# First attention: padded keys in place of padded queries, one bank of maxima for four heads

### What does this kernel compute?

```python
scores = jnp.einsum('bhsd,bhtd->bhst', q, k) * ATTN_SCALE     # q, k: rotary, 8 features a head
scores = jnp.where(causal, -jnp.inf, scores)
probs = jax.nn.softmax(scores, axis=-1)
out = jnp.einsum('bhst,bhtd->bhsd', probs, v)
...
x = x + _L0_attn_a_ref(_layernorm(x), ...)
x = x + _L0_ffn_ref(_layernorm(x), ...)
x = x + _L0_attn_b_ref(_layernorm(x), ...)
x = x + _L0_ffn_ref(_layernorm(x), ...)
```

### What does the change do?

The zeros move from the queries to the keys: `KZ` holds for each head its keys on its own partitions, and `QB` the four heads' queries unpadded. A bank of maxima now is one query tile against one key tile for four heads, in one matmul that reads 4 x 128 columns of `KZ`. The row of ones is loaded into `KZ` once by 12 DMAs. The joint reduction and the turn are done for each half of the queries as soon as its banks are done (10 banks, then 26), and the turn's copy becomes an addition of the queries into `QX`, which the second pass reads; the DMAs of the rows go.

```diff
-def max_units():
-    diag = [([(4 * g + a, 4 * g + a, 1) for a in range(4)], (4 * g, 1, 4), (7, 1)) for g in range(2)]
-    full = [([(qt, 0, 4)], (qt, 1, 1), (0, 4)) for qt in range(4, 8)]
-    rest = [([(2, 0, 2), (6, 4, 2)], (2, 4, 2), (4, 2)),
-            ([(3, 0, 2), (7, 4, 2)], (3, 4, 2), (4, 2)),
-            ([(1, 0, 1), (3, 2, 1), (5, 4, 1), (7, 6, 1)], (1, 2, 4), (6, 1))]
-    return diag + full + rest
...
-    first = [[("max", G, j, i) for j in range(9) for i in range(HG)] + [("turn", G, h) for h in range(2)]
-             for G in range(NG)]
+    flow = [x for G in range(NG) for h in range(2)
+            for x in [("max", G, qt, kt) for qt in range(4 * h, 4 * h + 4) for kt in range(qt, -1, -1)] + [("turn", G, h)]]
...
-        QB = [sb(f"QB{i}", [P, HG, S], f32r) for i in range(3)]
-        KX = [sb(f"KX{i}", [P, S], f32r) for i in range(3)]
+        QB = [sb(f"QB{i}", [P, S], f32r) for i in range(3)]
+        KZ = [sb(f"KZ{i}", [P, HG, S], f32r) for i in range(3)]
...
+                        nc.gpsimd.memset(one[:, :].bitcast(f32), 1.0).then_inc(filled, 1)
...
-                sp.dma_start(words(q_dram[:, :, MR].rearrange("g i s -> (g i) s")), words(QB[2][0:U, 0, :])).then_inc(qk_st[0], 16)
+                for G in range(3):
+                    for i in range(HG):
+                        r = slice(GR * i + MR, GR * i + MR + 1)
+                        sp.dma_start(words(KZ[G][r, i, :]), words(one[r, :])).then_inc(one_ld, 16)
...
-                        for qt, kt, n in pieces:
-                            ins = nc.tensor.matmul(o[:, at:at + n * P], QB[G % 3][:, i, qt * P:(qt + 1) * P],
-                                                   KX[G % 3][:, kt * P:(kt + n) * P],
-                                                   start=not masked, stop=not masked or at + n * P == C)
-                            at += n * P
+                        ins = nc.tensor.matmul(o.rearrange("p (i k) -> p i k", k=P), QB[G % 3][:, qt * P:(qt + 1) * P],
+                                               KZ[G % 3][:, :, kt * P:(kt + 1) * P], start=qt != kt, stop=True)
...
-                            pe.wait_ge(nm_ready, G + 1)
+                            pe.wait_ge(nm_ready, 2 * G + h + 1)
...
-                        ins = nc.tensor.matmul(PS[:, 3 + 2 * (t % 2) + r, off:C], KX[G % 3][:, kt * P:(kt + 1) * P],
-                                               QB[G % 3][:, 2 * pair + r, g * C + off:(g + 1) * C], start=True, stop=True)
+                        ins = nc.tensor.matmul(PS[:, 3 + 2 * (t % 2) + r, off:C],
+                                               KZ[G % 3][:, 2 * pair + r, kt * P:(kt + 1) * P],
+                                               QX[G % 2][:, g * C + off:(g + 1) * C], start=True, stop=True)
...
-                        nc.vector.tensor_reduce(to, o4, AX.X, ALU.max, negate=True).then_inc(m_free, 1)
-                        if j == 8 and i == HG - 1:
+                        nc.vector.tensor_reduce(NMP[G % 2][:, :, qt, kt:kt + 1], o4, AX.X, ALU.max,
+                                                negate=True).then_inc(m_free, 1)
+                        if qt % 4 == 3 and kt == 0:
                             dve.wait_ge(m_free, m + 1)
-                            nc.vector.tensor_reduce(NM[:, :, :].rearrange("p t (i r) -> p i t r", r=GR)[:, :, :, MR],
-                                                    NMP[G % 2][:, :, :, :], AX.X, ALU.min).then_inc(nm_ready, 1)
+                            half = slice(qt - 3, qt + 1)
+                            nc.vector.tensor_reduce(
+                                NM[:, half, :].rearrange("p t (i r) -> p i t r", r=GR)[:, :, :, MR],
+                                NMP[G % 2][:, :, half, :], AX.X, ALU.min).then_inc(nm_ready, 1)
...
-                        nc.vector.tensor_copy(MT[G % 2][:, cs], o).then_inc(m_free, 1)
+                        nc.vector.tensor_tensor(QX[G % 2][:, cs], o, QB[G % 3][:, cs], ALU.add).then_inc(m_free, 1)
```

More of the change, by code:

```diff
@@ L275 @@
 STEPS = 24
-def max_units():
-    diag = [([(4 * g + a, 4 * g + a, 1) for a in range(4)], (4 * g, 1, 4), (7, 1)) for g in range(2)]
-    full = [([(qt, 0, 4)], (qt, 1, 1), (0, 4)) for qt in range(4, 8)]
-    rest = [([(2, 0, 2), (6, 4, 2)], (2, 4, 2), (4, 2)),
-            ([(3, 0, 2), (7, 4, 2)], (3, 4, 2), (4, 2)),
-            ([(1, 0, 1), (3, 2, 1), (5, 4, 1), (7, 6, 1)], (1, 2, 4), (6, 1))]
-    return diag + full + rest
 def bank_stream():
-    first = [[("max", G, j, i) for j in range(9) for i in range(HG)] + [("turn", G, h) for h in range(2)]
-             for G in range(NG)]
-    flow = [x for G in range(NG) for x in first[G]]
-    each = len(first[0])
+    flow = [x for G in range(NG) for h in range(2)
+            for x in [("max", G, qt, kt) for qt in range(4 * h, 4 * h + 4) for kt in range(qt, -1, -1)] + [("turn", G, h)]]
+    each = len(flow) // NG
     total = NG * STEPS
@@ L314, in attention_a @@
 def attention_a(nc, X, xh, xl, ident, PS, d):
-    q_dram = nc.dram_tensor("q_a", [NG, HG, MR + 1, S], f32r, kind="Internal").ap()
+    q_dram = nc.dram_tensor("q_a", [NG, HG, MR, S], f32r, kind="Internal").ap()
     k_dram = nc.dram_tensor("k_a", [NG, HG, MR, S], f32r, kind="Internal").ap()
@@ L328, in attention_a @@
         mask4 = sb("mask4", [P, 2, C], f32r)
-        wide_ld, wo_ld, split, v_ready, filled = (sem(n) for n in ("wide_ld", "wo_ld", "split", "v_ready", "filled"))
+        wide_ld, wo_ld, one_ld, split, v_ready, filled = (
+            sem(n) for n in ("wide_ld", "wo_ld", "one_ld", "split", "v_ready", "filled"))
         qk_st = [sem(f"qk_st{b}") for b in range(B)]
@@ L336, in load_group @@
                 rows = slice(GR * i, GR * i + MR)
-                sp.dma_start(words(QB[G % 3][GR * i:GR * i + MR + 1, i, :]), words(q_dram[G, i])).then_inc(kq_ld[G % 3], 16)
-                sp.dma_start(words(KX[G % 3][rows, :]), words(k_dram[G, i])).then_inc(kq_ld[G % 3], 16)
+                sp.dma_start(words(QB[G % 3][rows, :]), words(q_dram[G, i])).then_inc(kq_ld[G % 3], 16)
+                sp.dma_start(words(KZ[G % 3][rows, i, :]), words(k_dram[G, i])).then_inc(kq_ld[G % 3], 16)
         with ExitStack() as c:
@@ L373, in attention_a @@
             layernorm_transposed(nc, "ln1", X, xh, xl, ident, PS, prepare)
+            one = sb("one", [P, S], f32r)
             qkh = sb("qkh", [P, 2, N], f32r)
@@ L386, in store @@
             def store(eng, b, w):
-                to = (q_dram, k_dram)[w][b * GB:(b + 1) * GB, :, 0:MR].rearrange("g i (r d) s -> (g i) r d s", d=DA)
+                to = (q_dram, k_dram)[w][b * GB:(b + 1) * GB].rearrange("g i (r d) s -> (g i) r d s", d=DA)
                 for r, src in enumerate(((qkh, qkl, qkh), (qkh, qkh, qkl))[w]):
@@ L396, in _ @@
                     store(sp, 0, w)
-                sp.wait_ge(filled, 15)
-                sp.dma_start(words(q_dram[:, :, MR].rearrange("g i s -> (g i) s")), words(QB[2][0:U, 0, :])).then_inc(qk_st[0], 16)
-                sp.wait_ge(qk_st[0], 112)
+                sp.wait_ge(filled, 16)
+                for G in range(3):
+                    for i in range(HG):
+                        r = slice(GR * i + MR, GR * i + MR + 1)
+                        sp.dma_start(words(KZ[G][r, i, :]), words(one[r, :])).then_inc(one_ld, 16)
+                sp.wait_ge(qk_st[0], 96)
                 for G in range(3):
@@ L460, in _ @@
                     if n == 4:
+                        nc.gpsimd.memset(one[:, :].bitcast(f32), 1.0).then_inc(filled, 1)
                         for i in range(3):
-                            nc.gpsimd.memset(QB[i][:, :, :].bitcast(f32), 0.0).then_inc(filled, 1)
-                            nc.gpsimd.memset(KX[i][:, :].bitcast(f32), 1.0).then_inc(filled, 1)
+                            nc.gpsimd.memset(QB[i][:, :].bitcast(f32), 0.0).then_inc(filled, 1)
+                            nc.gpsimd.memset(KZ[i][:, :, :].bitcast(f32), 0.0).then_inc(filled, 1)
                         for i in range(2):
@@ L491, in attention_a @@
         by_step, place = bank_stream()
-        units = max_units()
         TOTAL = NG * STEPS
@@ L503, in attention_a @@
             sem = lambda n: c.enter_context(nc.semaphore(f"ca_{n}"))
-            MT = [sb(f"MT{i}", [P, S], f32r) for i in range(2)]
+            QX = [sb(f"QX{i}", [P, S], f32r) for i in range(2)]
             PT = [sb(f"PT{i}", [P, 2, C], f32) for i in range(NPB)]
@@ L512, in attention_a @@
                                  "ot_ready", "r_ready"))
-            row_ld = [sem(f"row_ld{i}") for i in range(2)]
             block = c.enter_context(nc.Block())
@@ L522, in chunk @@
                 return 2 * (n // 12) + (n % 12 > 3)
[L524 to L529, removed]
             @block.sync
             def _(sp):
-                load_rows(sp, 0)
-                load_rows(sp, 1)
                 for G in range(3, NG):
@@ L538, in _ @@
                     sp.wait_ge(s_ready, STEPS * (G - 2))
+                    sp.wait_ge(m_free, place["turn", G - 3, 1] + 1)
```

(49 more changed lines are left out.)

### What does the profiler show before the change?

The page is one execution under the profiler, slowest core; times in us unless marked ns, Lnnn a source line. Parts: engine busy times, 40 slices in busy tenths (PEclk is TensorE's granted clock), DMA queues, the critical chain, the costliest instruction groups (busy, mean ns, idle before and its releaser), DMA issues. The chain is left out here.

```text
span 1716.6 us, 27101 instructions
## 1 busy us (share of the span) xinstructions
PE 1546.6 (90%) x8690; PEld 1255.7 (73%) x8690; DVE 1367.7 (80%) x2212; ACT 983.3 (57%) x1690; POOL 521.5 (30%) x484
## 2 busy tenths in 40 slices
PE   4399999986989965999999999999999999877997
PEld 3276666653768844888888888888888888755886
DVE  6277767735869861999999999999999999776897
ACT  2015555573545524777777777777777777534553
POOL 5301111122245432333232333322333322023553
PEclk9559999997989987999999999999999999978999
DMA  3500000000043338322333322333332233003533
GB/s 112 177 1 20 20 21 20 20 1 29 8 96 84 74 130 257 70 54 52 83 73 86 86 59 58 67 73 86 86 75 59 49 86 74 10 19 54 89 83 62
DMA packets 81500, 114.21 MB, mean 67 GB/s; under 512 B 7266, under 2 KB 59490, under 8 KB 81315
## 3 DMA queue, kind: packets, MB, share of 16 engines
q1 hardware_dynamic: 80578, 110.32, 27.8%
q10 hardware_dynamic: 864, 3.15, 0.5%
HBM read 46.99 MB, written 15.99 MB: 37 GB/s over the span
## 5 line engine op out<-in xcount | busy, mean ns | idle before, releaser
L242 ACT ACTIVATE ab_PTh<-PS 128x512 fp32r<-128x512 f32 x512 | 278.6, 596 | 213.5 <-PE PS L196 213.4
L248 DVE TENSOR_TENSOR ab_PTl<-PS,ab_PTh 128x512 fp32r<-128x512 f32 x512 | 329.5, 686 | 30.2 <-ACT ab_PTh L242 19.8
L222 DVE TENSOR_REDUCE ab_nmax<-PS 128x1 f32<-128x1024 f32 x256 | 311.2, 1216 | 30.5 <-PE PS L184 30.5
L228 ACT ACTIVATE ab_probs<-PS,ab_nmax 128x1024 f32<-128x1024 f32 x256 | 287.1, 1121 | 2.3 <-DVE ab_nmax L222 2.3
L196 PE MATMUL PS<-ident,ab_probs 128*128 128x128 f32 x2048 | 266.5, 273 | 0.1
L196 PEld LDWEIGHTS PS<-ident,ab_probs 128*128 128x128 f32 x2048 | 237.6, 141 | 27.8 <-issue 1.0
L682 DVE TENSOR_REDUCE pa_NMP<-PS 128x4 f32<-128x512 f32 x288 | 181.8, 685 | 87.1 <-PE PS L560 68.2
L182 PE MATMUL PS<-ab_K,ab_QS 128*128 128x512 f32 x512 | 223.5, 437 | 14.2 <-PEq L1150 12.5
L184 PE MATMUL PS<-ab_K,ab_QS 128*128 128x512 f32 x512 | 202.0, 395 | 0.0
L213 PE MATMUL PS<-ab_PTl,ab_V 128*128 128x512 f32 x512 | 201.8, 394 | 0.0
L651 ACT ACTIVATE ca_PT<-PS 128x1024 f32<-128x1024 f32 (+1 forms) x192 | 149.0, 811 | 92.0 <-PE PS L593 89.8
(11 more groups left out here) (187 smaller groups left out, 2728.1 us busy)
## 6 DMA issues: line engine op xcount, KB each, us to landing
e_cw<-cw SPq DMA_DIRECT2D x16, 1024.0 KB, 16.2
ab_K<-ab_rh SPq DMA_DIRECT2D x64, 256.0 KB, 4.9
ab_K<-ab_T SPq DMA_DIRECT2D x64, 256.0 KB, 5.1
ab_QS<-ab_rh SPq DMA_DIRECT2D x32, 256.0 KB, 2.9
ab_QS<-ab_T SPq DMA_DIRECT2D x32, 256.0 KB, 3.7
ab_VS<-v_b SPq DMA_DIRECT2D x16, 512.0 KB, 4.0
e_raw<-in_f_w SPq DMA_DIRECT2D x20, 384.0 KB, 16.1
v_b<-ab_probs SPq DMA_DIRECT2D x8, 512.0 KB, 2.7
```

Of the source, the lines that this page charges most:

```text
L222: nc.vector.tensor_reduce(nmax[:, k % 4:k % 4 + 1], src, AX.X, ALU.max, negate=True).then_inc(A.max_ready, 1)
L228: nc.scalar.activation(prob[k % 2][:, 0:w], flat(bank(k))[:, 0:w], ACT.Exp, bias=nmax[:, k % 4:k % 4 + 1], scale=1.0, **kw).then_inc(A.p_r ...
L242: nc.scalar.activation(part(k, PTh, a, b), src(m, a, b), ACT.Copy).then_inc(A.ph_ready, 1)
L248: nc.vector.tensor_tensor(part(k, PTl, a, b), src(m, a, b), part(k, PTh, a, b), ALU.subtract).then_inc(A.pl_ready, 1)
```

### How fast was the old version?

| what | before |
|---|---|
| time, median of 3 (lowest to highest) | 1713.61 us (1712.7 to 1717.99) |
| the profiled execution: time, span | 1718.32 us, 1716.6 us |
| TensorE busy, whole span | 1546.6 us (90%) |
| VectorE busy, whole span | 1367.7 us (80%) |
| ScalarE busy, whole span | 983.3 us (57%) |
| reductions to maxima in the first attention | 288, 181.8 us |
| first and last joint reduction to `NM` start at | 105.0 and 358.8 us |

### What was predicted before the run?

Neither TensorE nor VectorE alone was taken to set the pace while maxima are made. A gain of 4 us at the start plus 5 to 6 us over seven steady groups gave 1704 us, range 1695 to 1713.

### Faster or slower?

Change in run time: -0.32%.

| what | before | after |
|---|---|---|
| time, median of 7 (lowest to highest) | 1713.61 us (1711.03 to 1717.99) | 1707.83 us (1706.19 to 1711.62) |
| the profiled execution's span | 1716.6 us | 1709.7 us |
| one steady group of the first attention | 35.81 us | 34.66 us |
| from the copy of the second group's turn to that of the last group's (six groups; after: the second halves) | 218.68 us | 214.60 us |
| the first attention ends, and the experts behind it begin their statistics, at | 403.8 us | 393.5 us |

The ratio is 0.9968, with a 95% interval of 0.9953 to 0.9984: 5.8 us faster, where 9.6 us were forecast.

What follows compares the result with a forecast made beforehand.

Steps and rivals of the forecast that it cites:

- TensorE's saving: Steady group: merged masked banks save 8 x 0.21 us and the mask matmuls 4 x 0.21 us, about 2.5 us.
- How much of it reaches VectorE: Steady group: waits at masked banks go and the gap at value matmuls shrinks, in all about 2 us.
- a shorter gap at the burst of value matmuls: Steady group: VectorE's 4.05 us wait before one reduction shrinks by half a microsecond or so.
- The price of the second turn: Steady group: the drain comes twice and costs 1.2 us, leaving net 0.8 us, 5 to 6 us over seven groups.
- The start: First groups: 9.4 us of idle VectorE saved, less 3 to 4 us for extra turns and about 1 us for memsets; gain 4 us.
- two sets of eight masked banks: Start, half clock: each set loses 8 x 0.59 us, together 9.4 us of idle VectorE.
- the memsets: Start: longer memsets give back about 1 us of the gain.
- The turn's copy with an addition: Turn of the maxima: adding the queries in the copy costs about the same as the plain copy.
- the row DMAs free nothing: Steady groups: the row DMAs were issued a group early, so dropping them gains nothing.

Runs made afterwards that it cites:

- the second pair: The changed kernel and the kernel before, each run once more without an edit on another chip: 1707.85 us and 1713.79 us.

### Why was the prediction right in direction and too large?

**Main cause of the outcome.** The gain is small because the turn of the maxima, split in two, gives back about two thirds of what the banks bring in the steady groups. The change brings merged banks in a new order, and a turn of the maxima split in two halves. Banks and order shorten a steady group of the first attention from 35.81 to 33.70 us. The split turn gives 0.96 us of that back in every group, and another 1.53 us in two of six groups. With the two turns joined again at the end of the group, and nothing else altered, the kernel took 1689.59 us, a ratio of 0.9874 to the kernel before, where the change as made has 0.9968 (1707.83 against 1713.61 us). Over six groups the joined kernel gains 12.9 us (218.68 to 205.74 us) and the change as made 4.1 us (to 214.60 us); the second drain, the stretch in which TensorE stands idle until VectorE has reduced every bank made so far, took the other 8.9 us, with the fall of the clock behind it in two groups. One pair of traces places 10.5 us of the gain from joining in the first attention (its end moves from 393.5 to 383.0 us) and nearly 8 us in the two stages of experts behind it. Joining doesn't touch those stages, and each of them also differs by up to about 3 us between two executions of one kernel, so what of these 8 us it brings is not shown.

**TensorE's saving: right in the sum.** The forecast took 0.21 us per 128-column piece from the spacing at the half clock, and 2.5 us per group. The trace has TensorE busy for 34.20 us before and 31.71 us after. With only the masked banks in four pieces again it was busy for 32.89 us, 1.2 us more, where the forecast's eight times 0.21 us are 1.7 us, so the parts of the sum were not met as well as the sum. For one isolated matmul of N columns the Trainium skill (TensorE: Matmul & The Clock Gate, section Back-to-back issue gap) has a gap of about N / 1.2 ns at the half clock, and it says that in a stream of weight loads and matmuls both set the spacing. This case agrees with both: the 512-column mask comes to 0.43 us as the difference of two spacings (1.28 and 0.85 us), and the 128-column pieces, each with weights of their own, took 0.21 us at the half clock, twice what the formula gives for the matmul alone.

**How much of it reaches VectorE: right in size, half right in reason.** The forecast had 2 us per group, from short waits at masked banks that would vanish and a shorter gap at the burst of value matmuls; with the turns joined it was 2.1 us (35.81 to 33.70 us), and the gap at the burst fell from 4.05 to 3.53 us. But the forecast put all this down to the merged matmul. With only the order of the old banks changed, so that masked banks stand apart, the kernel before took 1701.60 us and a group 34.60 us: an order alone brings 1.2 us. What merging brings was measured in the changed kernel: with its masked banks split into four pieces again, a group took 35.72 us in place of 34.66 us and the kernel 1723.93 us.

**The price of the second turn: the step that was mis-sized.** The forecast charged 1.2 us for each group's second drain. A clean group, one in which the clock does not fall, paid 0.96 us; over the six groups it was 1.5 us on average. What the forecast left out is what TensorE's new idle stretch can set off: in two groups of each of two traces, the granted clock was at 0.50 (1.2 GHz) for some 3 us behind the first half's turn, and the group took 1.53 us more (36.19 in place of 34.66 us). In the two traces of the kernel before, and with the turns joined, no group has such a fall; TensorE stands idle there for 1.33 and 1.40 us at the one turn, against 1.53 us at the first half's turn after the change. Why the clock falls in some groups is open, as the others have an idle stretch of 1.54 us and no fall. That the default state is throttled and activity lifts it is what the Trainium skill says (TensorE: Matmul & The Clock Gate, section What's actually happening); the trace agrees in that TensorE stood idle for 1.53 us at the turn ahead of the fall. Six groups gained 4.1 us (218.68 to 214.60 us), where 5 to 6 us were forecast for seven.

**The start: mis-sized too.** The forecast gained 4 us there. Measured from the program's begin to the copy of the second group's turn, two pairs of traces have 3.6 us of gain (141.35 to 137.73 us) and 0.6 us of loss (135.52 to 136.14 us), so that the first pair comes near the forecast is luck. One term was read too high: two sets of eight masked banks were to cost 9.4 us of waits, but the first three banks stood ready, and the trace has 7.4 us. Two things were missing. The row of ones, loaded by twelve DMAs of 4 KB, occupies the issuing queue for 8.28 us and holds the loads of keys and queries back by 6.7 us, of which 0.8 us reach the first reduction (79.26 to 80.05 us; 2.9 us in the second pair); the forecast had charged only the memsets. And the start depends on when TensorE's granted clock rises: with most of the difference behind the first reduction, that of the kernel before moved by 5.8 us between two executions.

**The rest.** The turn's copy with an addition takes 0.69 us as the plain copy did, as forecast. That the row DMAs free nothing was not tested by itself. From the last turn's copy to the end of the first attention, the kernel before took 43.8 us in both its traces and the changed kernel 41.2 and 42.8 us; the forecast had no term for this gain of 2.6 and 1.0 us, and its cause is open. That the drain is a wait and not work was shown: with each turn three banks later and the same instructions, a group took 32.45 us and the kernel 1685.56 us.

### What carries over to other kernels?

Where two engines share a few banks in one order, look at the order before the instructions: to set heavy banks apart from each other took a group from 35.81 to 34.60 us here by one edited line, where the whole change came to 34.66 us (ratios 0.9938 and 0.9968, with intervals that overlap). A step that needs everything ahead of it to be finished drains the pipeline at each place it stands, so split it only with other work put between its reduction and its use: three banks in between turned a ratio of 0.9968 into 0.9852. One-row DMAs ahead of the loads hold these back by their issue time, 0.69 us each here for only 4 KB.

### What did the runs show that was not expected?

- A drain in TensorE's stream can cost more than its own wait: 1.53 us of idle at a turn was followed, in two of six groups, by about 3 us at a granted clock of 0.50 and a group 1.53 us longer. With the masked banks in four pieces, five of six groups were about that much longer.
- Twelve DMAs of 4 KB took 8.28 us to issue on one queue, 0.69 us each, while the 100 KB loads of the kernel before took about 0.34 us each from one issue to the next.
- Two executions of the kernel before ended their first attention at 403.8 and 398.0 us, with the granted clock at 0.50 and 0.84 between 86 and 96 us, while groups without a fall of the clock repeat within 0.03 us in one kernel. A steady group tells more than the place where a stage ends.
